# Normalised rows of the two top-k attentions written by ScalarE with a scale and a shift

## The chip, the cores and the metric

The kernel runs on one NeuronCore of a Trainium2 chip. The metric is the device time of one execution in microseconds (us). A core has five engines that run their own instruction streams in order and meet at semaphores: TensorE (PE in the profile), VectorE (DVE), ScalarE (ACT), GpSimd (POOL) and SyncE (SP), which here issues all DMAs.

## The reference

Two decoder layers on x [32, 128, 128] (batch, tokens, features), each of self-attention, cross-attention on a context of the same shape, and a feed-forward stage of 8 experts. After each of the six stages, `x = layernorm(x + stage(x))` without gain and bias. The two stages that the change concerns:

```python
def _layernorm(x, axis=-1, eps=1e-05):
    m = jnp.mean(x, axis=axis, keepdims=True)
    v = jnp.var(x, axis=axis, keepdims=True)
    return (x - m) / jnp.sqrt(v + eps)

# stage 1, L0_attn: 16 heads of 8, relative bias, top 32 of 128 keys
scores = jnp.einsum('bhqd,bhkd->bhqk', q, k) / math.sqrt(D) + pos_bias
thresh = jax.lax.top_k(scores, 32)[0][..., -1:]
weights = softmax(where(scores >= thresh, scores, -inf)) * head_gates
x = _layernorm(x + (weights @ v) @ Wo.T + bo)

# stage 5, L1_xattn: 16 heads of 8, top 64 of 128 keys of the context
scores = jnp.einsum('bhqd,bhkd->bhqk', Q, K) / sqrt(8)
topk_scores, idx = jax.lax.top_k(scores, 64)
x = _layernorm(x + (softmax(topk_scores) @ V[idx]) @ Wo.T + bo)
```

## The kernel before

The six stages run one after the other, each in a block of its own that ends with a barrier; between them x lies in device memory. A stage of attention works through the 32 batches in slots: in slot t each engine handles a different step of the batches t+2 to t-3, so the batches overlap as in a pipeline. A slot has four quads (q = 0 to 3) of four heads. Each engine's order is written out by hand: `slot(t)` in each engine's block lists what it does in quad 0, 1, 2, 3. Stages 1, 2 and 4 share the function `attention`; `topk=32` picks out stage 1, and stages 2 and 4 (`topk=0`) take other branches (`in_parts`). Stage 5 is the function `pivot_attention`.

Both top-k stages end a batch in the same way. TensorE adds projection, bias and residual in the PSUM bank Y (`project_out`, semaphore `y_done`). VectorE takes `bn_stats` and `bn_aggr` of it, which leave mean and variance in `mv` (`stats_ready`). GpSimd computes `var_eps` and `rstd`, the inverse standard deviation (`rstd_ready`). VectorE then writes the normalised row in `apply`: one `tensor_scalar` on Y, minus the mean, times `rstd`, into `x_new` (`x_ready`), and SyncE stores it. The semaphore `x_ready` also lets TensorE write the bank Y for the next batch (`transpose_on`).

Where these steps stand:

- Stage 1 (names `L_attn_...` in the profile up to 900 us). VectorE: statistics of batch t-2 at the start of quad 2 (L961, L963), then the search `top_k` of quad 2, then `apply` (L975) at the start of quad 3, then `top_k` of quad 3. `top_k` is four rounds of MAX8 (L926) with MATCH_REPLACE8 (L935) between them. GpSimd in quad 2: `keep_top` for quad 1 (four comparisons L509 and a product L513), two blocks of keys (L560), then `var_eps` and `rstd` (L566, L568). ScalarE copies scores to SBUF (L819), takes exponentials (L802) and copies transposed weights (L838).
- Stage 5 (`L_xattn_...` from 1900 to 2660 us). VectorE's `step(t, q)` finds the cut between rank 64 and 65 with two MAX8 (L1732, L1759) around a pivot; it places the cut (L1625, a product of two small SBUF tiles) after ordering the scores (L1711). `apply` of batch t-3 (L1692) stands near the end of the step of quad 0, ahead of `settle`, whose sequencer instructions release the cut to GpSimd (`cut_ready`, L1665). `statistics` of batch t-2 (L1685, L1687) ends the step of quad 3. `settle` has a second way: where some row's cut lies over 15 ranks from the pivot, or two values at the cut are closer than 2^-20 of their size, VectorE searches the quad again in full (L1650, L1654). GpSimd per quad: `keep_top` (four comparisons L1346, product L1353) and blocks of keys (L1363), in quad 1 also centred keys (L1359), and in quad 3, between comparisons and product, `inverse_std` (L1368, L1370).

SyncE stores `x_new` in slot order; in stage 5 the load of `o_tok` (L1315) stands behind the store.

Of the kernel before, what the change touches and what calls it, by code (L numbers as in the profile page):

```python
# [17 lines left out]
ALU = mybir.AluOpType  # L18
# [3 lines left out]
P = 128  # L22
# [162 lines left out]
def attention(nc, name, c, x, kv, out, wq, bq, wk, bk, wv, bv, wo, bo, *,  # L185
# [30 lines left out]
    with ExitStack() as ctx:  # L216
# [41 lines left out]
        mv = sb("mv", [P, 2])  # L258
        var_eps = sb("var_eps", [P, 1])
        rstd = sb("rstd", [P, 1])  # L260

        x_bo = sb("x_bo", [P, P])
        x_sum = sb("x_sum", [P, P])
# [98 lines left out]
        step_begun = sem("step_begun")  # L362
        var_ready = sem("var_ready")
        rstd_ready = sem("rstd_ready")
        x_summed = sem("x_summed")
        x_bo_ready = sem("x_bo_ready")
        if in_parts:
# [21 lines left out]
        with nc.Block() as block:  # L389
# [96 lines left out]
            def _(pool):  # L486
# [29 lines left out]
                def slot(t):  # L516
                    for q in range(NQ):
# [45 lines left out]
                        if q == 2 and b.within(NB):  # L563

                            wait(pool, stats_ready, b, 1, 1)
                            pool.tensor_tensor(var_eps[:], mv[:, 1:2], c.eps[:], ALU.add).then_inc(var_ready, 1)  # L566
                            wait(pool, var_ready, b, 1, 1)
                            pool.tensor_tensor(rstd[:], var_eps[:], c.minushalf[:], ALU.pow)\  # L568
                                .then_inc(rstd_ready, 1)

                slots(pool, slot, NB, EARLY)

# [194 lines left out]
            def _(act):  # L767
# [37 lines left out]
                def slot(t):  # L805
                    ahead, prev, prev2 = t.plus(1 + EARLY), t.plus(-1), t.plus(-2)
                    for q in range(NQ):
# [63 lines left out]
                        if q == 2 and scrambled and ahead.within(NB):  # L871
                            wait(act, pick_done, ahead, 4, 2)
                            wait(act, kbd_ready, t, NQ, NQ)
                            act.activation(k32[:], PROJ[:], ACT.Copy).then_inc(picked, 1)
                        if q == 2 and prev.within(NB):
                            wait(act, pv_done, prev, NQ, NQ)
                            wait(act, ot_done, prev2, 1, 1)
                            act.activation(o_raw[:], O[:], ACT.Copy).then_inc(o_copied, 1)
# [8 lines left out]
            def _(dve):  # L887
# [63 lines left out]
                def layer_norm(t, q):  # L951

                    b = t.plus(-2)
                    if q == 2 and b.within(NB):
                        wait(dve, y_done, b, 1, 1)
                        if not add_on_pe:
                            wait(dve, x_bo_ready, b, 1, 1)
                            wait(dve, x_ready, b.plus(-1), 1, 1)
                            dve.tensor_tensor(x_sum[:], Y[:, 0:P], x_bo[:], ALU.add).then_inc(x_summed, 1)
                            wait(dve, x_summed, b, 1, 1)  # L960
                        n = own(dve.bn_stats(stats[:], Y[:, 0:P] if add_on_pe else x_sum[:]))  # L961
                        dve.wait_ge(chain, n)
                        dve.bn_aggr(mv[:], stats[:]).then_inc(stats_ready, 1)  # L963
                    if in_parts:

                        if q == 0 and t.plus(-3).within(NB):
                            apply(t.plus(-3))
                    elif q == 3 and b.within(NB):
                        apply(b)

                def apply(b):

# [156 lines left out]
def pivot_attention(nc, name, c, x, kv, out, wq, bq, wk, bk, wv, bv, wo, bo, *, topk):  # L1129
# [16 lines left out]
    with ExitStack() as ctx:  # L1146
# [56 lines left out]
        mv = sb("mv", [P, 2])  # L1203
        var_eps = sb("var_eps", [P, 1])
        rstd = sb("rstd", [P, 1])
        x_new = sb("x_new", [P, 2, P])

        S = c.banks[0:2]
# [65 lines left out]
        p_ready = sem("p_ready")  # L1274
        var_ready = sem("var_ready")
        rstd_ready = sem("rstd_ready")

        N_WEIGHTS = 4 + 3 + 1
        N_SET_ACT = 2
# [3 lines left out]
        with nc.Block() as block:  # L1283
# [41 lines left out]
            def _(pool):  # L1325
# [40 lines left out]
                def inverse_std(b):  # L1366
                    wait(pool, stats_ready, b, 1, 1)
                    pool.tensor_tensor(var_eps[:], mv[:, 1:2], c.eps[:], ALU.add).then_inc(var_ready, 1)  # L1368
                    wait(pool, var_ready, b, 1, 1)
                    pool.tensor_tensor(rstd[:], var_eps[:], c.minushalf[:], ALU.pow).then_inc(rstd_ready, 1)  # L1370

                def slot(t):
                    ahead, prev2 = t.plus(1), t.plus(-2)
# [140 lines left out]
            def _(act):  # L1514
# [36 lines left out]
                def copy_pT(b, j):  # L1551
# [4 lines left out]
                    wait(act, pv_done, p, NQ, n + 1)  # L1556
                    act.activation(pT[:, j % 2, :, :], PT[:], ACT.Copy).then_inc(pT_ready, 1)

                def slot(t):
                    ahead, ahead2, prev, prev2 = t.plus(1), t.plus(2), t.plus(-1), t.plus(-2)  # L1560
                    for q in range(NQ):
                        exponentials(*quad(t, q, -1))
                        if q == 0 and ahead.within(NB):
# [25 lines left out]
                        if q == 2 and prev2.within(NB):  # L1589
                            wait(act, ont_done, prev2, 1, 1)  # L1590
                            act.activation(oT[:], Y[:, 0:P], ACT.Copy).then_inc(oT_ready, 1)
                        if q == 3 and ahead2.within(NB):
                            wait(act, proj_done, ahead2, 1, 1)
                            act.activation(lin[:, 0, :], PROJ[:, 0:P], ACT.Identity, bias=bq_s[:], scale=scale * TWICE)\
# [10 lines left out]
            def _(dve):  # L1605
# [80 lines left out]
                    dve.wait_ge(chain, n)  # L1686
                    dve.bn_aggr(mv[:], stats[:]).then_inc(stats_ready, 1)  # L1687

                def apply(b):
                    wait_par(dve, stored, b.plus(-2), 16)  # L1690
                    wait(dve, rstd_ready, b, 1, 1)
                    dve.tensor_scalar(x_new[:, b.par, :], Y[:, 0:P], mv[:, 0:1], rstd[:, 0:1],  # L1692
                                      ALU.subtract, ALU.mult).then_inc(x_ready, 1)

                listed = [0]

                def step(t, q):
                    ahead, prev2, prev3 = t.plus(1), t.plus(-2), t.plus(-3)  # L1700
# [55 lines left out]
                    if has_now:  # L1756
                        for h in range(QH):
                            dve.wait_ge(chain, rest[h])
                            listed[0] = own(dve.max(near[:, q % 2, h, 9:17], y[:, h, :]))  # L1759
                    if q == 0 and prev3.within(NB):  # L1760
                        apply(prev3)
                    if has_last:
                        settle(before, j)
                    if q == 3 and prev2.within(NB):
# [569 lines left out]
```

## Time and profile before

| what | value |
|---|---|
| median of 3 runs (lowest, highest) | 2919.75 us (2917.82, 2921.79) |
| the profiled execution | 2923.34 us, its span 2921.6 us |
| busy over the span: DVE, PE, POOL, ACT | 84%, 75%, 70%, 59% |
| stage 1 | up to about 890 us, DVE in 9 tenths of nearly every slice |
| stage 5 | 1900 to 2660 us, DVE and POOL 9 tenths, ACT 8 |

A shares line tells how busy an engine is on the mean of all stages. The change touches two stages with different limits, so the two are read apart: first who waits in each, then the order of time around the instruction that moves.

### The profile page before, as it was taken

The numbers are of one execution on the slowest core, as the hardware profiler recorded it, in microseconds if no ns is written. First come the engines' busy times: TensorE is split into PE (matmuls) and PEld (weight loads), VectorE is DVE, ScalarE is ACT, GpSimd is POOL, SyncE is SP. The second block draws the span as 40 slices with busy tenths as digits, with TensorE's granted clock in tenths as the row PEclk, the third lists the DMA queues.
The fourth block names the chain that finished last, engine by engine and source line by source line (L and its number), as shares of the span: only waits on it lengthen the run. The fifth ranks groups of instructions, "written<-read, shape, count | busy, mean of one in ns | idle before, by whom it ended". The sixth has DMA issues, their size and how long they took to land. (4 is left out here: it accounts for less than half of the span.)

```text
span 2921.6 us, 75130 instructions
## 1 busy us (share of the span) xinstructions
PE 2178.6 (75%) x24633; PEld 1413.8 (48%) x24633; DVE 2456.8 (84%) x10974; ACT 1735.8 (59%) x5608; POOL 2031.5 (70%) x2516
## 2 busy tenths in 40 slices
PE   5766676676666999699987997677776667744998
PEld 2333333333324666577764665345554444423776
DVE  7999999999994998667765887699999999895676
ACT  3444444444434888355545886688888888852444
POOL 5767767776764777455555776599889999864555
PEclk8778777778777999699997999788889998875999
DMA  2000000000002333100004332011111111101000
GB/s 68 7 9 8 9 7 9 8 9 7 9 6 77 116 116 108 34 4 8 8 12 120 109 108 77 16 20 21 21 21 22 21 21 21 20 10 37 4 12 15
DMA packets 223372, 97.68 MB, mean 33 GB/s; under 512 B 89618, under 2 KB 210084, under 8 KB 222884
## 3 DMA queue, kind: packets, MB, share of 16 engines
q1 hardware_dynamic: 222884, 92.06, 11.4%
q8 instruction: 199, 3.26, 0.5%
q14 instruction: 289, 2.37, 0.3%
HBM read 60.51 MB, written 31.47 MB: 31 GB/s over the span
## 5 line engine op out<-in xcount | busy, mean ns | idle before, releaser
L509 POOL TENSOR_SCALAR L_attn_keep<-L_attn_s,L_attn_top 128x128 f32<-128x128 f32 x512 | 299.8, 603 | 227.3 <-DVE L_attn_top L926 227.3
L2131 POOL TENSOR_TENSOR L_ffn_hid_lo<-L_ffn_hid,L_ffn_hid_hi 128x512 fp32r<-128x512 f32 x216 | 278.8, 1291 | 239.9 <-ACT L_ffn_hid_hi L2208 239.7
L1346 POOL TENSOR_SCALAR L_xattn_keep<-L_xattn_s,L_xattn_cut 128x128 f32<-128x128 f32 x512 | 345.6, 691 | 78.6 <-DVEq L1665 78.3
L926 DVE MAX8 L_attn_top<-L_attn_work 128x8 f32<-128x128 f32 x1536 | 340.7, 302 | 0.0
L665 PE MATMUL bank<-ident,L_attn_p 128*128 128x128 f32 x1024 | 180.6, 305 | 207.1 <-POOL L_attn_p L513 207.1
L665 PEld LDWEIGHTS bank<-ident,L_attn_p 128*128 128x128 f32 x1024 | 134.3, 155 | 352.5 <-POOL L_attn_p L513 341.8
L935 DVE MATCH_REPLACE8 L_attn_work<-L_attn_top,L_attn_work 128x128 f32<-128x128 f32 x1024 | 276.6, 300 | 0.0
L2268 DVE TENSOR_TENSOR L_ffn_prod<-L_ffn_silu,bank 128x512 f32<-128x512 f32 x216 | 148.3, 687 | 147.0 <-PE bank L2146 134.4
L2218 ACT ACTIVATE L_ffn_silu<-bank 128x512 f32<-128x512 f32 x216 | 129.1, 598 | 233.1 <-PE bank L2146 231.1
L819 ACT ACTIVATE L_attn_s<-bank 128x512 f32<-128x512 f32 x128 | 76.4, 597 | 268.7 <-PE bank L650 268.7
L1435 PE MATMUL bank<-L_xattn_k_bd,L_xattn_q 128*128 128x512 f32 x256 | 154.0, 686 | 63.1 <-POOL L_xattn_k_bd L1363 33.9
L644 PE MATMUL bank<-L_attn_k_bd,L_attn_q_t 128*128 128x512 f32 x256 | 196.8, 862 | 0.5 <-POOL L_attn_k_bd L560 0.5
L650 PE MATMUL bank<-L_attn_bias_sb,flip 128*128 128x512 f32 x256 | 180.6, 798 | 0.0
L802 ACT ACTIVATE L_attn_p<-bank,L_attn_neg_max 128x128 f32<-128x128 f32 x512 | 147.8, 384 | 53.3 <-DVE L_attn_neg_max L1108 49.7
L802 ACT ACTIVATE L_attn_p<-L_attn_s,L_attn_neg_max 128x128 f32<-128x128 f32 x512 | 162.3, 391 | 28.0 <-DVE L_attn_neg_max L939 28.0
L802 ACT ACTIVATE L_xattn_p<-bank,L_xattn_neg_max 128x128 f32<-128x128 f32 x512 | 147.9, 383 | 51.1 <-DVE L_xattn_neg_max L1108 47.3
L513 POOL TENSOR_TENSOR L_attn_p<-L_attn_p,L_attn_keep 128x512 f32<-128x512 f32 x128 | 162.2, 1268 | 19.9 <-POOL L_attn_keep L509 19.9
L1353 POOL TENSOR_TENSOR L_xattn_p<-L_xattn_p,L_xattn_keep 128x512 f32<-128x512 f32 x128 | 162.8, 1272 | 14.6 <-POOL L_xattn_keep L1346 0.6
L1525 ACT ACTIVATE L_xattn_p<-L_xattn_s,L_xattn_neg_max 128x128 f32<-128x128 f32 x512 | 172.6, 476 | 0.0
L545 POOL TENSOR_TENSOR L_xattn_k_bd<-L_xattn_k_st,quadmask 96x512 fp32r<-96x512 f32 x128 | 130.7, 1042 | 51.8 <-DMA L_xattn_q_st<-L_xattn_parts 51.8
L1451 PE MATMUL bank<-ident,L_xattn_p 128*128 128x128 f32 x512 | 100.8, 329 | 83.3 <-POOL L_xattn_p L1353 81.3
L1535 ACT ACTIVATE L_xattn_v_side<-bank,L_xattn_side 128x128 f32<-128x128 f32 x512 | 148.3, 397 | 19.1 <-DVE L_xattn_side L1619 19.1
(325 smaller groups left out, 7550.0 us busy)
## 6 DMA issues: line engine op xcount, KB each, us to landing
L_xattn_parts<-L_xattn_split SPq DMA_DIRECT2D x32, 256.0 KB, 2.2
L_attn_parts<-L_attn_split SPq DMA_DIRECT2D x32, 256.0 KB, 2.0
L_xattn_k_st<-L_xattn_parts SPq DMA_DIRECT2D x96, 64.0 KB, 1.9
L_xattn_q_st<-L_xattn_parts SPq DMA_DIRECT2D x96, 64.0 KB, 2.0
L_attn_k_st<-L_attn_parts SPq DMA_DIRECT2D x96, 64.0 KB, 1.9
L_attn_q_st<-L_attn_parts SPq DMA_DIRECT2D x96, 64.0 KB, 2.0
x_after<-L_attn_x_new SPq DMA_DIRECT2D x64, 64.0 KB, 1.5
L_xattn_x_tok<-x_after SPq DMA_DIRECT2D x64, 64.0 KB, 1.9
```

The source lines that it names most:

```text
L509: op = pool.tensor_scalar(keep[:, h, :], s_sb[:, j, h, :], least, None, ALU.is_ge)
L513: op = pool.tensor_tensor(p_sb[:, j, :, :], p_sb[:, j, :, :], keep[:], ALU.mult)
L644: mm = pe.matmul(dst, lhs, k_bd[:, b.par, QH * j:QH * j + QH, :], start=True, stop=not added)
L650: mm = pe.matmul(dst, c.flip[:], bias_sb[:, QH * j:QH * j + QH, :], start=False, stop=True)
L665: mm = pe.transpose(PT[j % 2][:, P * h:P * h + P], p_sb[:, j, h, :], c.ident[:])
L802: op = act.activation(p_sb[:, j, h, :], src, ACT.Exp, bias=neg_max[:, j, h:h + 1])
L926: op = dve.max(top8[:, j, h, r, :], src[:, j, h, :])
L935: op = dve.match_replace(out=work[:, j, h, :], in_to_replace=top8[:, j, h, r, :], in_values=(work if r else s_sb)[:, j, h, :], imm_value=T ...
L1346: op = pool.tensor_scalar(keep[:, h, :], s_sb[:, b.par, j, h, :], cut[:, j, h:h + 1], None, ALU.is_ge)
L1353: pool.tensor_tensor(p_sb[:, j, :, :], p_sb[:, j, :, :], keep[:], ALU.mult).then_inc(p_ready, 1)
L1525: op = act.activation(p_sb[:, j, h, :], s_sb[:, b.par, j, h, :], ACT.Exp, bias=neg_max[:, j, h:h + 1])
L2131: pool.tensor_tensor(hid_lo[:, n % 2, :], hid[:, n % 2, :], hid_hi[:, n % 2, :].bitcast(F32), ALU.subtract).then_inc(hid_lo_ready, 1)
```

## The change

In both top-k stages `apply` leaves VectorE for ScalarE. `(y - mean) * rstd` becomes `y * rstd + shift` with `shift = -mean * rstd`, which an activation computes with a per-row scale and bias. GpSimd makes the shift with two more instructions on 128x1 behind `rstd`, the second of which waits for both of the tiles that it reads. In stage 1 ScalarE runs the activation in quad 3 behind its copy of transposed weights, in stage 5 in quad 0 at the same place. VectorE no longer waits for `rstd_ready` or for the store.

```diff
+            shift = sb("shift", [P, 1])
+            mean_neg = sb("mean_neg", [P, 1])
...  GpSimd, stage 1, quad 2 (the same in inverse_std of stage 5)
                             pool.tensor_tensor(rstd[:], var_eps[:], c.minushalf[:], ALU.pow)\
                                 .then_inc(rstd_ready, 1)
+                            if topk:
+                                pool.tensor_scalar(mean_neg[:], mv[:, 0:1], -1.0, None, ALU.mult)\
+                                    .then_inc(rstd_ready, 1)
+                                wait(pool, rstd_ready, b, 2, 2)
+                                pool.tensor_tensor(shift[:], mean_neg[:], rstd[:], ALU.mult).then_inc(shift_ready, 1)
...  ScalarE, stage 1
+                        if topk and q == 3 and prev2.within(NB):
+                            wait_par(act, stored, prev2.plus(-2), 16)
+                            wait(act, shift_ready, prev2, 1, 1)
+                            act.activation(x_new[:, prev2.par, :], Y[:, 0:P], ACT.Identity, bias=shift[:],
+                                           scale=rstd[:]).then_inc(x_ready, 1)
...  VectorE, stage 1
-                    elif q == 3 and b.within(NB):
-                        apply(b)
...  ScalarE, stage 5
+                def apply(b):
+                    wait_par(act, stored, b.plus(-2), 16)
+                    wait(act, shift_ready, b, 1, 1)
+                    act.activation(x_new[:, b.par, :], Y[:, 0:P], ACT.Identity, bias=shift[:], scale=rstd[:])\
+                        .then_inc(x_ready, 1)
...
+                        if q == 0 and prev3.within(NB):
+                            apply(prev3)
...  VectorE, stage 5
-                def apply(b):
-                    wait_par(dve, stored, b.plus(-2), 16)
-                    wait(dve, rstd_ready, b, 1, 1)
-                    dve.tensor_scalar(x_new[:, b.par, :], Y[:, 0:P], mv[:, 0:1], rstd[:, 0:1],
-                                      ALU.subtract, ALU.mult).then_inc(x_ready, 1)
...
-                    if q == 0 and prev3.within(NB):
-                        apply(prev3)
```

## Rows read from the trace of the kernel before

**Rows 1.** Page, busy tenths in 40 slices of 73 us.
```profile
DVE  7999999999994998667765887699999999895676
```

**Rows 2.** Groups by line, 100 to 620 us: shapes, count | busy us, mean ns | idle before.
```profile
L926 DVE MAX8 L_attn_top<-L_attn_work 128x8 f32<-128x128 f32 x936 | 207.0, 300 | 0.0
```

**Rows 3.** L975 from 400 to 460 us: ns min/median/max, first and last start us.
```profile
L975 DVE TENSOR_SCALAR L_attn_x_new<-bank,L_attn_mv,L_attn_rstd x2: 409/410/410, 413.0 to 439.7; 128x128 f32<-128x128 f32 x2
```

**Rows 4.** Timeline of DVE, stage 1: start us, us, instruction; quad with nothing between.
```profile
398.90 0.89 DVE L926 MAX8 L_attn_top<-L_attn_work 128x8 f32<-128x128 f32 x4
399.68 0.88 DVE L926 MAX8 L_attn_top<-L_attn_s 128x8 f32<-128x128 f32 x4
```

**Rows 5.** The same, around L975.
```profile
411.96 0.87 DVE L926 MAX8 L_attn_top<-L_attn_work 128x8 f32<-128x128 f32 x4
412.96 0.41 DVE L975 TENSOR_SCALAR L_attn_x_new<-bank,L_attn_mv,L_attn_rstd 128x128 f32<-128x128 f32 x1
413.28 0.87 DVE L926 MAX8 L_attn_top<-L_attn_s 128x8 f32<-128x128 f32 x4
```

**Rows 6.** Timeline of POOL, stage 1, quads 2 and 3.
```profile
412.01 0.19 POOL L566 TENSOR_TENSOR L_attn_var_eps<-L_attn_mv,eps 128x1 f32<-128x1 f32 x1
412.28 0.57 POOL L568 TENSOR_TENSOR L_attn_rstd<-L_attn_var_eps,minushalf 128x1 f32<-128x1 f32 x1
413.06 2.33 POOL L509 TENSOR_SCALAR L_attn_keep<-L_attn_s,L_attn_top 128x128 f32<-128x128 f32 x4 [0.22 <-DVE L_attn_top L926]
```

**Rows 7.** Timeline of ACT, stage 1, quad 3.
```profile
413.11 0.28 ACT L811 ACTIVATE L_attn_xkT<-bank 128x128 f32<-128x128 f32 x1 [1.25 <-PE bank L591]
415.19 0.60 ACT L819 ACTIVATE L_attn_s<-bank 128x512 f32<-128x512 f32 x1 [1.81 <-PE bank L650]
```

**Rows 8.** L844, an activation with scale and bias: ns min/median/max, first and last start.
```profile
L844 ACT ACTIVATE L_attn_oT<-bank,L_attn_bv_g,L_attn_bcol x32: 457/458/458, 73.8 to 883.7; 128x128 f32<-128x128 f32 x32
```

**Rows 9.** Timeline of DVE, stage 5, the step that holds L1692.
```profile
2303.90 0.30 DVE L1685 BATCH_NORM_STATS2 L_xattn_stats<-bank 128x6 f32<-128x128 f32 x1 [0.88 <-PE bank L1483]
...
2309.70 0.38 DVE L1692 TENSOR_SCALAR L_xattn_x_new<-bank,L_xattn_mv,L_xattn_rstd 128x128 f32<-128x128 f32 x1
2310.01 0.27 DVE L1636 TENSOR_TENSOR L_xattn_pair<-L_xattn_near,bank 128x128 f32<-128x128 f32 x1
2310.21 0.67 DVE L1711 SCALAR_TENSOR_TENSOR L_xattn_y<-L_xattn_v_side 128x512 f32<-128x512 f32 x1
```

**Rows 10.** Timeline of POOL, stage 5, one batch later.
```profile
2309.68 2.82 POOL L1346 TENSOR_SCALAR L_xattn_keep<-L_xattn_s,L_xattn_cut 128x128 f32<-128x128 f32 x4 [0.37 <-DVEq L1665]
...
2324.16 1.26 POOL L1353 TENSOR_TENSOR L_xattn_p<-L_xattn_p,L_xattn_keep 128x512 f32<-128x512 f32 x1
```

**Rows 11.** Timeline of POOL, stage 5, quads 3 and 0.
```profile
2326.40 2.34 POOL L1346 TENSOR_SCALAR L_xattn_keep<-L_xattn_s,L_xattn_cut 128x128 f32<-128x128 f32 x4
2328.70 0.59 POOL L1368 TENSOR_TENSOR L_xattn_var_eps<-L_xattn_mv,eps 128x1 f32<-128x1 f32 x1
...
2329.92 1.27 POOL L1353 TENSOR_TENSOR L_xattn_p<-L_xattn_p,L_xattn_keep 128x512 f32<-128x512 f32 x1
...
2334.44 0.61 POOL L1346 TENSOR_SCALAR L_xattn_keep<-L_xattn_s,L_xattn_cut 128x128 f32<-128x128 f32 x1 [2.25 <-DVEq L1665]
```

**Rows 12.** Timeline of DVE over the same stretch.
```profile
2327.91 0.30 DVE L1685 BATCH_NORM_STATS2 L_xattn_stats<-bank 128x6 f32<-128x128 f32 x1 [1.95 <-PE bank L1483]
...
2330.32 0.89 DVE L1625 TENSOR_TENSOR bank<-L_xattn_signs,L_xattn_side 128x4 f32<-128x4 f32 x1
```

**Rows 13.** POOL, four comparisons whose second meets L1711 (DVE row below).
```profile
2370.59 2.54 POOL L1346 TENSOR_SCALAR L_xattn_keep<-L_xattn_s,L_xattn_cut 128x128 f32<-128x128 f32 x4
```

**Rows 14.** DVE, L1711 at that time.
```profile
2370.69 0.80 DVE L1711 SCALAR_TENSOR_TENSOR L_xattn_y<-L_xattn_v_side 128x512 f32<-128x512 f32 x1
```

**Rows 15.** Timeline of ACT, stage 5, quad 1, behind the place of the new activation.
```profile
2312.62 0.60 ACT L1569 ACTIVATE L_xattn_q<-bank 128x512 f32<-128x512 f32 x1 [0.48 <-PE bank L1417]
```

**Rows 16.** Waits, 1950 to 2640 us: us in total, times, longest us.
```profile
POOL L_xattn_keep L1346 <- DVEq L1665: 69.4, 57, 19.5
```

More of the change, by code:

```diff
@@ L364, in attention @@
         rstd_ready = sem("rstd_ready")
+        shift_ready = sem("shift_ready")
         x_summed = sem("x_summed")
@@ L569, in slot @@
                                 .then_inc(rstd_ready, 1)
+                            if topk:
+                                pool.tensor_scalar(mean_neg[:], mv[:, 0:1], -1.0, None, ALU.mult)\
+                                    .then_inc(rstd_ready, 1)
+                                wait(pool, rstd_ready, b, 2, 2)
+                                pool.tensor_tensor(shift[:], mean_neg[:], rstd[:], ALU.mult).then_inc(shift_ready, 1)
                 slots(pool, slot, NB, EARLY)
@@ L1205, in pivot_attention @@
         rstd = sb("rstd", [P, 1])
+        shift = sb("shift", [P, 1])
+        mean_neg = sb("mean_neg", [P, 1])
         x_new = sb("x_new", [P, 2, P])
@@ L1276, in pivot_attention @@
         rstd_ready = sem("rstd_ready")
+        shift_ready = sem("shift_ready")
         N_WEIGHTS = 4 + 3 + 1
@@ L1370, in inverse_std @@
                     pool.tensor_tensor(rstd[:], var_eps[:], c.minushalf[:], ALU.pow).then_inc(rstd_ready, 1)
+                    pool.tensor_scalar(mean_neg[:], mv[:, 0:1], -1.0, None, ALU.mult).then_inc(rstd_ready, 1)
+                    wait(pool, rstd_ready, b, 2, 2)
+                    pool.tensor_tensor(shift[:], mean_neg[:], rstd[:], ALU.mult).then_inc(shift_ready, 1)
                 def slot(t):
@@ L1557, in copy_pT @@
                     act.activation(pT[:, j % 2, :, :], PT[:], ACT.Copy).then_inc(pT_ready, 1)
+                def apply(b):
[3 more added lines that the diff above has]
+                        .then_inc(x_ready, 1)
                 def slot(t):
-                    ahead, ahead2, prev, prev2 = t.plus(1), t.plus(2), t.plus(-1), t.plus(-2)
+                    ahead, ahead2, prev, prev2, prev3 = (t.plus(n) for n in (1, 2, -1, -2, -3))
                     for q in range(NQ):
@@ L1687, in statistics @@
                     dve.bn_aggr(mv[:], stats[:]).then_inc(stats_ready, 1)
-                def apply(b):
-                    wait_par(dve, stored, b.plus(-2), 16)
-                    wait(dve, rstd_ready, b, 1, 1)
-                    dve.tensor_scalar(x_new[:, b.par, :], Y[:, 0:P], mv[:, 0:1], rstd[:, 0:1],
-                                      ALU.subtract, ALU.mult).then_inc(x_ready, 1)
                 listed = [0]
                 def step(t, q):
-                    ahead, prev2, prev3 = t.plus(1), t.plus(-2), t.plus(-3)
+                    ahead, prev2 = t.plus(1), t.plus(-2)
                     now, last, soon = (t, q), quad(t, q, -1), quad(t, q, 1)
```

## Prediction

> **What bounds the kernel now.** The busy tenths of the page say where to look: VectorE is at 9 tenths through the whole of stage 1 and again through stage 5 (slices 27 to 36 of 40) [rows 1]. The edit saves VectorE work in both, so the question is for each stage whether VectorE is what the others wait for, or only busy.
>
> Stage 1. The groups by line show the search's MAX8, 936 of them, with 0.0 us of idle time before them [rows 2]; its inputs are always there, and VectorE never rests. GpSimd waits for it before its comparisons [rows 6], and ScalarE waits for TensorE by over 1 us at a time [rows 7]. So stage 1 lasts as long as VectorE's list of work, and what leaves the list shortens it. One batch takes 26.7 us (413.0 to 439.7) [rows 3]; 30 of the 32 run at that pace.
>
> Stage 5. Here I followed the waits back through the timelines. VectorE's step of quad 0 starts with the statistics, which waited 0.88 us for TensorE [rows 9]. It releases the cut, and GpSimd starts its comparisons at 2309.68 [rows 10]: 5.78 us later. GpSimd then works without a gap to the end of the product at 2325.42 [rows 10]: 15.74 us. TensorE transposes and projects, and the next statistics start at 2327.91 after a wait of 1.95 us [rows 12]: 2.49 us. The sum, 24.0 us, is one batch, and the chain is closed: VectorE 5.8, GpSimd 15.7, TensorE 1.4 to 2.5. The instruction that goes is not on it. GpSimd's comparisons start 0.02 us before it does [rows 9, 10]: the sequencer had sent `cut_ready` while the MAX8s still ran. What comes after it on VectorE, quads 1 to 3, ends in the wait for TensorE. Followed through 24 batches, this chain holds L1692 in 2.
>
> **The change, stage 1.** Where nothing stands between two quads, the next MAX8 starts 0.78 us after the last group began [rows 4]. With L975 between it is 1.32 us (411.96 to 413.28) [rows 5]. The difference, 0.54 us, is the instruction (0.31 of pitch) and a wait of some 0.2 for `rstd`, which ends at 412.85 [rows 5, 6]. Both go: 30 x 0.54 = 16.2 us off. The lower bound is the pitch alone, should the wait turn up elsewhere: 30 x 0.31 = 9.3 us.
>
> What is added lies beside this. On GpSimd: an operation on 128x1 takes 0.19 us, and one that waits for it starts 0.27 us after it began [rows 6]. I price `mean_neg` with its wait at 0.27 and `shift` at 0.14 more, 0.41 us. The trace has no `tensor_scalar` of this size, so the bounds are 0.3 and 1.3, the latter if both cost what a `var_eps` of 0.59 us with its gap of 0.08 does [rows 11]; I take 0.5. GpSimd's next comparisons, queued behind, then start at about 413.3 or a little later instead of 413.06 [rows 6]. It waits for VectorE again a quad later, so the delay ends there, and TensorE's next work on those weights has slack before it waits for `o_n`. On ScalarE: an activation with scale and bias takes 458 ns [rows 8], about 0.05 more than L975. It waits for `shift` to about 413.3; behind it stand the copy of x, which sat idle 1.25 us and moves from 413.1 to about 413.8, and the copy of scores at 415.19, which TensorE releases [rows 7]. Cost nothing; if that cover were gone, VectorE would wait for scores, 4 us further on. No table load is due: the function Identity with scale and bias is already in this stage's mix [rows 8]. On SP, the store of x waits 0.4 us longer, and the load behind it is for the slot after next. At the drain of the stage nothing hides the chain: +0.5 us. Stage 1: -15.7 us.
>
> **The change, stage 5.** Four terms.
> (a) L1692 itself: 0.31 us of pitch (2309.70 to 2310.01) [rows 9], off the chain in all but about 2 batches: -0.6 us; if it were always on it, 31 x 0.31 = -9.6.
> (b) GpSimd's comparisons are slowed by L1711. Four of them take 2.34 us undisturbed [rows 11], and 2.82 in quad 0, where L1711 starts 0.53 us after them [rows 9, 10]; where it starts 0.10 us after them they take 2.54 [rows 13, 14]. With L1692 gone L1711 comes 0.31 us earlier, at about +0.2. These four are on the chain. I take -0.2 in the 22 batches of this kind, -4.4 us, and +0.28 in the 9 where L1711 now stands at +0.8 and would move to +0.5: +2.5. Bounds: -0.48 and +0.1 a batch.
> (c) `mean_neg` and `shift`, 0.5 us, come between comparisons and product of quad 3, off the chain, but ahead of the block of keys and the comparisons of quad 0. The slack there is 0.37 us in some 10 batches [rows 10] and 0.9 to 2.25 in the others [rows 11]: 10 x 0.13 = +1.3 us.
> (d) In 9 of 28 batches, the first at 2040.8 and the last at 2614.1 us, the product L1353 starts 2.01 us after the statistics (2329.92 against 2327.91) and VectorE's L1625 at 2.41; it then takes 0.89 us, to the product's end, instead of 0.15 [rows 11, 12]. That is 0.75 us on the chain. The new instructions move the product to 2.01 + 0.5, behind L1625, which then runs free: 9 x -0.75 = -6.8 us. But the margin is thin: with an addition below 0.40 the collision stays and lasts longer. I take two thirds, -4.5 us.
> With +0.5 for the drain: -0.6 - 4.4 + 2.5 + 1.3 - 4.5 + 0.5 = -5.2 us.
>
> The rows say that VectorE and GpSimd exclude each other for whole instructions: L1625 ends 0.02 us after GpSimd's product does [rows 11, 12]. The Trainium skill, SBUF — State Buffer, SBUF: two separate sides, states it as a rule: the port pair that the two share is an exclusive lock, which a VectorE operation with two SBUF inputs needs and L1692, whose tensor comes from PSUM, would not. By that rule alone the two added GpSimd operations are two more holders of the lock, and (d) could go either way; that is in the first rival.
>
> ScalarE in stage 5: the activation comes before exponentials and a copy that sat idle 0.48 us for TensorE [rows 15]; its pitch of 0.3 to 0.46 fits in. The exponentials end 0.4 later, and their product comes some 5 us after that. On SP the load of `o_tok` waits behind the store, which moves by about 1 us; TensorE wants it 10 us later.
>
> **The sum.** -15.7 - 5.2 = -20.9 us against the profiled run's 2923.34 us, 2902.4. The median of the runs lies 3.6 us lower, at 2919.75; the same change there gives 2898.9, and I say 2899.
>
> **The rivals.**
> Forecast, 2893 to 2906, chance 0.62.
> (1) Nothing in stage 5: the chain finds another 0.3 us of wait in each batch, or the lock falls badly, and (b) to (d) end between 0 and +8 us: 2904 to 2912. For it: the chain of stage 5 has three engines within 10% of it, so each is ready to take over. Chance 0.16.
> (2) The rounding changes the work. `y * rstd + shift` rounds otherwise than `(y - mean) * rstd`, stage 1's result differs in the last bits, and stage 5 decides by the data whether to search a quad in full. There is one such quad now, worth 19.5 us of GpSimd's waiting [rows 16]. Carrying the reference in double precision, I find it: a row of batch 29 with 80 scores above the pivot, which no rounding moves. But two rows (batches 5 and 26) have cuts 1.8 and 1.4 units of 2^-20 apart, where below 1 triggers a search, and noise of single precision behind stage 1 moves them by about 1 unit. An extra search gives -20.9 + 20 = about 2919, no change. Chance 0.12.
> (3) Slower: GpSimd becomes the bound of stage 5. Its chain in [rows 10] has no gap but the 0.37 us. If the additions cost more than the slack (0.37 to 2.25 us, mean about 1.2 [rows 10, 11]) by 0.7 us a batch, 30 batches eat the 20.9 us; that takes 1.9 us for two operations on 128x1, against 1.3 as the dearest bound. With one extra search besides, 0.1 us is enough. 2926 or more. Chance 0.04.
> (4) It doesn't do all it says: stage 1's wait reappears, 0.31 a batch instead of 0.54, or more comes off stage 5 since VectorE is the bound there (a): 2906, or 2885 to 2892. Chance 0.06.
>
> **How the numbers follow.** The likeliest is 2899. The range takes in the forecast, the first rival nearly whole, and the better side of (4): 2888 to 2913; left out are (2), (3) and edges, under 0.2. A measurement of this kernel can tell about 0.2%, 5.8 us, from no change, which puts the border at 2913.9: faster 0.83, within 0.2% 0.12 (rival 2 and the edge of 1), slower 0.05.
>
> **What would show it.** In stage 1: a batch of 26.15 us instead of 26.7, MAX8 0.78 us after MAX8 at every quad 3, no idle time on VectorE. In stage 5: still statistics waiting for TensorE, now by 0.3 us more, batches of 23.4 us on the mean instead of about 24, L1625 at 0.15 us in quad 0, GpSimd's waits for `cut_ready` in quad 0 shorter by 0.5. L1650 x32 means one full search, x64 two. It would be wrong if VectorE showed waits in stage 1, if L1625 still took 0.9 us or more, or if GpSimd's waits in quad 0 were gone.

## The result, and the profile after

The changed kernel takes 2905.19 us, the median of 6 runs (2902.44 to 2907.53), the kernel before on the same chip 2921.29 (6 runs): a ratio of 0.9941, 95% interval 0.9927 to 0.9956. That is 16 us off, where 20.9 were forecast; it lies in the predicted range of 2888 to 2913. The changed kernel measured a second time gave 2908.88 and 0.9959 (`changed_again` below). The profiled execution took 2903.95 us with a span of 2902.2, against 2923.34 and 2921.6. In those two traces stage 1's end accounts for 10 us; the rest is spread over stages that the edit does not touch and over stage 5, and it takes the experiments to say what of that is the change.

First the page's tenths of VectorE and the search of stage 1 (groups by line, 100 to 620 us), which answer to [rows 1] and [rows 2].

```profile
DVE  7999999999984999667755887699999999995666
```

```profile
L940 DVE MAX8 L_attn_top<-L_attn_work 128x8 f32<-128x128 f32 x948 | 204.1, 275 | 0.0
```

VectorE is full in stage 1 as before, and 948 instead of 936 of the MAX8 fit into the same 520 us. Next is the activation that writes the rows in stage 1, and the same batch's neighbours: the statistics by their line from 160 to 830 us, then three timelines (start us, us, instruction, idle time before).

```profile
L887 ACT ACTIVATE L_attn_x_new<-bank,L_attn_shift,L_attn_rstd x32: 453/458/458, 92.7 to 876.8; 128x128 f32<-128x128 f32 x32
...
L975 DVE BATCH_NORM_STATS2 L_attn_stats<-bank x26: 272/280/286, 164.2 to 823.0; 128x6 f32<-128x128 f32 x26
```

```profile
407.77 0.56 POOL L572 TENSOR_TENSOR L_attn_rstd<-L_attn_var_eps,minushalf 128x1 f32<-128x1 f32 x1
408.32 0.24 POOL L575 TENSOR_SCALAR L_attn_mean_neg<-L_attn_mv 128x1 f32<-128x1 f32 x1
408.64 0.19 POOL L578 TENSOR_TENSOR L_attn_shift<-L_attn_mean_neg,L_attn_rstd 128x1 f32<-128x1 f32 x1
408.80 2.39 POOL L513 TENSOR_SCALAR L_attn_keep<-L_attn_s,L_attn_top 128x128 f32<-128x128 f32 x4
```

```profile
408.93 0.46 ACT L887 ACTIVATE L_attn_x_new<-bank,L_attn_shift,L_attn_rstd 128x128 f32<-128x128 f32 x1 [2.03 <-POOL L_attn_shift L578]
409.29 0.27 ACT L820 ACTIVATE L_attn_xkT<-bank 128x128 f32<-128x128 f32 x1
409.44 0.60 ACT L828 ACTIVATE L_attn_s<-bank 128x512 f32<-128x512 f32 x1
```

```profile
407.46 0.86 DVE L940 MAX8 L_attn_top<-L_attn_work 128x8 f32<-128x128 f32 x4
408.24 0.85 DVE L940 MAX8 L_attn_top<-L_attn_s 128x8 f32<-128x128 f32 x4
...
410.04 0.35 DVE L953 TENSOR_SCALAR L_attn_neg_max<-L_attn_top 128x4 f32<-128x4 f32 x1
410.31 0.48 DVE L940 MAX8 L_attn_top<-L_attn_work 128x8 f32<-128x128 f32 x2
```

The first two rows are the boundary of quad 3: 408.24 - 407.46 = 0.78 us, where L975 stood before. The 25 periods from 164.2 to 823.0 make a batch 26.35 us, where it was 26.70 [rows 3] and 26.15 was forecast. The two additions cost GpSimd 408.80 - 408.32 = 0.48 us (0.5 forecast), the activation 0.46 us. What had no place in the forecast is L953, which negates a quad's maxima from SBUF to SBUF. It starts at 410.04 and VectorE's next instruction follows only 0.27 us later, where in the kernel before it always followed in 0.07 to 0.10 (one case, L939 there):

```profile
415.09 0.33 DVE L939 TENSOR_SCALAR L_attn_neg_max<-L_attn_top 128x4 f32<-128x4 f32 x1
415.16 0.88 DVE L926 MAX8 L_attn_top<-L_attn_work 128x8 f32<-128x128 f32 x4
```

A comparison of GpSimd had begun just before 410.04, as the row of that comparison alone shows:

```profile
409.98 0.63 POOL L513 TENSOR_SCALAR L_attn_keep<-L_attn_s,L_attn_top 128x128 f32<-128x128 f32 x1
```

In stage 5, one batch on GpSimd and the rows of VectorE that it meets:

```profile
2407.00 0.24 POOL L1386 TENSOR_SCALAR L_xattn_mean_neg<-L_xattn_mv 128x1 f32<-128x1 f32 x1
2407.32 0.19 POOL L1388 TENSOR_TENSOR L_xattn_shift<-L_xattn_mean_neg,L_xattn_rstd 128x1 f32<-128x1 f32 x1
2407.47 1.29 POOL L1368 TENSOR_TENSOR L_xattn_p<-L_xattn_p,L_xattn_keep 128x512 f32<-128x512 f32 x1
2408.72 1.04 POOL L1378 TENSOR_TENSOR L_xattn_k_bd<-L_xattn_kc,groupmask 128x512 f32<-128x512 f32 x1
2410.49 2.58 POOL L1361 TENSOR_SCALAR L_xattn_keep<-L_xattn_s,L_xattn_cut 128x128 f32<-128x128 f32 x4 [0.73 <-DVEq L1691]
2413.22 1.28 POOL L1368 TENSOR_TENSOR L_xattn_p<-L_xattn_p,L_xattn_keep 128x512 f32<-128x512 f32 x1
```

```profile
2404.98 0.30 DVE L1711 BATCH_NORM_STATS2 L_xattn_stats<-bank 128x6 f32<-128x128 f32 x1 [1.28 <-PE bank L1501]
...
2407.46 0.15 DVE L1651 TENSOR_TENSOR bank<-L_xattn_signs,L_xattn_side 128x4 f32<-128x4 f32 x1
...
2413.51 1.01 DVE L1651 TENSOR_TENSOR bank<-L_xattn_signs,L_xattn_side 128x4 f32<-128x4 f32 x1
```

The product now starts 2.49 us after the statistics instead of 2.01 [rows 11, 12]. `place_cut` (L1651, before L1625) slips in ahead of it in 0.15 us, where [rows 12] had 0.89. But in quad 1 it meets the next product and takes 1.01 us. The comparisons of quad 0 take 2.58 us in place of 2.82 [rows 10].

VectorE's waits over 600 us of stage 5 that hold no full search (us in total, times, longest), the kernel before and then the changed one, and GpSimd's likewise:

```profile
DVE L_xattn_stats L1685 <- PE bank L1483: 20.7, 18, 2.0
...
POOL L_xattn_keep L1346 <- DVEq L1665: 40.9, 49, 2.3
```

```profile
DVE L_xattn_stats L1711 <- PE bank L1501: 17.3, 21, 1.4
...
POOL L_xattn_keep L1361 <- DVEq L1691: 30.6, 43, 2.2
```

GpSimd's wait shrinks by 10 us, about what the additions put in its way (25 x 0.48 = 12), and VectorE's wait for the statistics falls by 3.4 us, where the prediction had it grow by 0.3 us a batch.

### The profile page after: what moved, and what is told of

The parts are those of the page before. It is cut to its first block and busy times, and to the rows that moved or that the text cites. A ratio compares the mean times of both kernels' runs of the same rounds, so it can differ in the third digit from the quotient of the medians.

```text
span 2902.2 us, 75262 instructions
## 1 busy us (share of the span) xinstructions
PE 2182.1 (75%) x24633; PEld 1417.8 (49%) x24633; DVE 2440.5 (84%) x10910; ACT 1760.3 (61%) x5672; POOL 2052.7 (71%) x2644
## 5 line engine op out<-in xcount | busy, mean ns | idle before, releaser
L1361 POOL TENSOR_SCALAR L_xattn_keep<-L_xattn_s,L_xattn_cut 128x128 f32<-128x128 f32 x512 | 339.5, 679 | 63.0 <-DVEq L1691 62.4
L940 DVE MAX8 L_attn_top<-L_attn_work 128x8 f32<-128x128 f32 x1536 | 330.7, 275 | 0.0
L949 DVE MATCH_REPLACE8 L_attn_work<-L_attn_top,L_attn_work 128x128 f32<-128x128 f32 x1024 | 270.1, 273 | 0.0
L811 ACT ACTIVATE L_attn_p<-L_attn_s,L_attn_neg_max 128x128 f32<-128x128 f32 x512 | 162.4, 391 | 20.9 <-DVE L_attn_neg_max L953 20.9
```

What stands on the lines that cost most here:

```text
L811: op = act.activation(p_sb[:, j, h, :], src, ACT.Exp, bias=neg_max[:, j, h:h + 1])
L940: op = dve.max(top8[:, j, h, r, :], src[:, j, h, :])
L949: op = dve.match_replace(out=work[:, j, h, :], in_to_replace=top8[:, j, h, r, :], in_values=(work if r else s_sb)[:, j, h, :], imm_value=T ...
L1361: op = pool.tensor_scalar(keep[:, h, :], s_sb[:, b.par, j, h, :], cut[:, j, h:h + 1], None, ALU.is_ge)
```

## The experiments

All ratios are against runs of the kernel before on the same chip, whose medians were 2921.29 us for `changed`, 2921.79 for `stage1_only`, `stage5_only`, `one_shift` and `pad_stage1`, 2921.43 for `stage5_dve_kept` and the two repeats, and 2923.12 for the rest; the first row is a measurement of its own. The last three columns are of the one profiled execution: the last `x_new` of stage 1, the first and last of stage 5, the span.

| kernel | median us (runs) | ratio, 95% interval | stage 1 last | stage 5 first, last | span |
|---|---|---|---|---|---|
| before | 2919.75 (3) | 1 | 887.0 | 1927.5, 2660.3 | 2921.6 |
| changed | 2905.19 (6) | 0.9941, 0.9927 to 0.9956 | 876.8 | 1913.6, 2638.3 | 2902.2 |
| stage1_only | 2904.15 (4) | 0.9937, 0.9920 to 0.9953 | 873.9 | 1913.3, 2641.6 | 2902.2 |
| stage5_only | 2921.02 (10) | 0.9999, 0.9986 to 1.0013 | 887.8 | 1929.6, 2659.7 | 2923.7 |
| one_shift | 2904.49 (4) | 0.9934, 0.9918 to 0.9951 | 872.9 | 1912.2, 2640.4 | 2901.6 |
| pad_stage1 | 2904.43 (4) | 0.9933, 0.9916 to 0.9949 | 872.5 | 1914.8, 2639.1 | 2902.8 |
| stage1_one_shift | 2907.03 (5) | 0.9944, 0.9931 to 0.9958 | 872.8 | 1914.2, 2644.9 | 2905.7 |
| stage5_no_adds | 2905.18 (5) | 0.9939, 0.9925 to 0.9952 | 875.2 | 1913.6, 2641.3 | 2904.6 |
| stage5_dve_three | 2911.32 (5) | 0.9964, 0.9950 to 0.9977 | 876.4 | 1920.2, 2652.7 | 2913.5 |
| stage5_gpsimd_four | 2910.38 (5) | 0.9961, 0.9948 to 0.9975 | 878.4 | 1917.1, 2649.5 | 2908.6 |
| stage5_dve_kept | 2912.10 (12) | 0.9964, 0.9953 to 0.9976 | 876.0 | 1914.9, 2642.9 | 2906.1 |
| changed_again | 2908.88 (7) | 0.9959, 0.9943 to 0.9974 | 875.2 | 1912.9, 2640.2 | 2902.4 |
| one_shift_again | 2905.44 (6) | 0.9939, 0.9921 to 0.9958 | 872.9 | 1914.0, 2641.7 | 2903.1 |

**Which stage gives the gain.** Two kernels, each with one half of the change: `stage1_only` keeps stage 5 as it was, `stage5_only` keeps stage 1.

```diff
 # stage1_only, stage 5: also without mean_neg and shift
-                        if q == 0 and prev3.within(NB):      # ScalarE
-                            apply(prev3)
+                    if q == 0 and prev3.within(NB):          # VectorE
+                        apply(prev3)
```

> The edit in stage 1 alone; stage 5 as before. The trace of the changed kernel has stage 1's batch at 26.36 us against 26.70 (10 us off the stage) and some 8 us off stage 5. If the stages add: this kernel is 10 to 12 us faster than the one before (stage 1's last store at about 877 us, stage 5 unchanged at 733 us from first to last store). Rival: the stages don't add, since the data or the clock of TensorE link them; then stage 5's length moves by more than 3 us here although its code is the old one.

> The edit in stage 5 alone. If the stages add: 5 to 8 us faster than before, stage 1's batch at 26.70 us, stage 5 from first to last store 725 us against 733. The forecast had 5.2 us for this stage from four terms. Rival: the 8 us seen in stage 5 are the phase in which TensorE's clock fell in that one execution, and the timed runs show 0 to 3 us.

Measured: stage 1's half alone gives 0.9937, as much as the whole; stage 5's half 0.9999, with an interval of 4 us to either side. To that accuracy the gain is stage 1's. In `stage1_only` the sign named for the rival did come: its stage 5, of the old code, took 728.3 us against 732.8. In `stage5_only` the statistics of stage 5 keep their pace (25 of them, so 24 periods; the kernel before first):

```profile
L1685 DVE BATCH_NORM_STATS2 L_xattn_stats<-bank x25: 268/299/300, 1945.4 to 2519.4; 128x6 f32<-128x128 f32 x25
```

```profile
L1699 DVE BATCH_NORM_STATS2 L_xattn_stats<-bank x25: 268/299/300, 1946.5 to 2520.5; 128x6 f32<-128x128 f32 x25
```

574.0 us both times, 23.92 a batch.

**Why stage 1 gave 0.35 us a batch and not 0.54.** Theory: L953 runs into the start of a GpSimd comparison, which the longer GpSimd step has moved there; it is a matter of phase. Rival: GpSimd's load itself. `one_shift` makes the shift with one instruction (less load), `pad_stage1` adds a third (more load).

```diff
 # one_shift, both stages
-    pool.tensor_scalar(mean_neg[:], mv[:, 0:1], -1.0, None, ALU.mult).then_inc(rstd_ready, 1)
-    wait(pool, rstd_ready, b, 2, 2)
-    pool.tensor_tensor(shift[:], mean_neg[:], rstd[:], ALU.mult).then_inc(shift_ready, 1)
+    wait(pool, rstd_ready, b, 1, 1)
+    pool.tensor_scalar(shift[:], mv[:, 0:1], rstd[:, 0:1], -1.0, ALU.mult, ALU.mult).then_inc(shift_ready, 1)
 # pad_stage1, stage 1 alone, behind the shift
+    pool.tensor_tensor(spare[:], c.eps[:], c.minushalf[:], ALU.add)
```

> Changed kernel, but the shift made by one GpSimd instruction (mean times rstd times -1) instead of two, the same values. Theory (lock): in stage 1, quad 3, the small tensor_scalar that negates the maxima (L953) arrives 0.05 us after a GpSimd comparison has begun and holds VectorE for 0.27 us instead of 0.07; with GpSimd 0.2 us earlier it arrives some 0.25 us into the comparison, where no such stall was seen, and stage 1's batch is 26.16 us instead of 26.36: 6 us faster than the changed kernel in stage 1, and 0 to 2 us in stage 5. Rival (load): VectorE is slower in stage 1 because GpSimd and ScalarE have more to do; then half of the additions gone gives a batch of 26.26 us at best.

> Changed kernel with one more small GpSimd instruction (an addition of two constants on 128x1, its result unused) behind the shift in stage 1. Theory (lock): it moves the comparisons of quad 3 by about 0.16 us, so L953 arrives at another point of a comparison and the stall goes although GpSimd has more to do: batch 26.16 us, about 6 us faster than the changed kernel. Rival (load): a little more load, the batch at 26.36 us or more.

Both end stage 1 about 4 us earlier than the changed kernel, the one with more load too. The statistics of stage 1 by their line, `one_shift` and `pad_stage1`, then of `one_shift` the two instructions of VectorE and the comparison that they meet:

```profile
L974 DVE BATCH_NORM_STATS2 L_attn_stats<-bank x26: 300/314/327, 164.4 to 818.6; 128x6 f32<-128x128 f32 x26
```

```profile
L977 DVE BATCH_NORM_STATS2 L_attn_stats<-bank x26: 300/320/332, 164.2 to 818.0; 128x6 f32<-128x128 f32 x26
```

```profile
408.51 0.20 DVE L952 TENSOR_SCALAR L_attn_neg_max<-L_attn_top 128x4 f32<-128x4 f32 x1
408.62 0.86 DVE L939 MAX8 L_attn_top<-L_attn_work 128x8 f32<-128x128 f32 x4
```

```profile
408.32 0.60 POOL L513 TENSOR_SCALAR L_attn_keep<-L_attn_s,L_attn_top 128x128 f32<-128x128 f32 x1
```

654.2 and 653.8 us over 25 periods, 26.17 and 26.15 us a batch: the forecast number. The negation now comes 0.19 us into the comparison instead of 0.06, and the next MAX8 follows after 0.11 instead of 0.27. In the changed kernel 27 of 30 batches have a pause of 0.2 us, in `stage1_only` 13 (its batches alternate between 26.15 and 26.34 us), in these two none. The load falls as the cause, and the place of the negation within the comparison is shown to be what counts. It does not decide alone: over the seven kernels with the same stage 1 as the changed one the pauses number 13, 14, 19, 20, 21, 27 and 28, and `stage1_only` has batches with and without a pause at the same 0.04 to 0.05 us into the comparison. What sets the number in one execution is not shown.

**A combination of the two findings.** `stage1_one_shift` has stage 1 of `one_shift` and stage 5 of the kernel before.

> The edit of stage 1 alone, with the shift made by one GpSimd operation instead of two (minus the mean times rstd); stage 5 as it was before. Theory: stage 1's batches are 26.16 us (the maxima's negation no longer meets the start of a GpSimd comparison) instead of 26.36 in the changed kernel, and stage 5's edit is worth nothing, so this is 3 to 5 us faster than the changed kernel by the profiled span: about 2901 us, ratio 0.993 to the kernel before. Rival, stage 5's edit is worth the 5.2 us that were forecast: this one is then no faster than the changed kernel, 2905 or more, though its stage 1 ends 4 to 6 us earlier.

Stage 1 did as expected (batches of 26.17 us, its last row at 872.8), but the whole did not follow: 0.9944, no faster than the changed kernel. The rival does not follow either, since `stage5_only` gave nothing. The experiment does not tell the two apart: the other stages vary by more (below).

**Stage 5, engine by engine.** Three kernels on the changed one: three VectorE instructions at the old place of the normalisation; four small GpSimd instructions behind the shift; no additions on GpSimd at all, which leaves the mean out of stage 5's rows.

```diff
 # stage5_dve_three, end of the step of quad 0
+    for i in range(3):
+        dve.tensor_scalar(spare[:, i, :], SMALL[:, 0:P], c.eps[:, 0:1], c.minushalf[:, 0:1], ALU.subtract, ALU.mult)
 # stage5_gpsimd_four, behind shift
+    for i in range(4):
+        pool.tensor_tensor(spare[:, i:i + 1], c.eps[:], c.minushalf[:], ALU.add)
 # stage5_no_adds
-    pool.tensor_scalar(mean_neg[:], mv[:, 0:1], -1.0, None, ALU.mult).then_inc(rstd_ready, 1)
-    pool.tensor_tensor(shift[:], mean_neg[:], rstd[:], ALU.mult).then_inc(shift_ready, 1)
-    wait(act, shift_ready, b, 1, 1)
-    act.activation(x_new[:, b.par, :], Y[:, 0:P], ACT.Identity, bias=shift[:], scale=rstd[:]).then_inc(x_ready, 1)
+    wait(act, rstd_ready, b, 1, 1)
+    act.activation(x_new[:, b.par, :], Y[:, 0:P], ACT.Identity, bias=c.eps[:, 0:1], scale=rstd[:]).then_inc(x_ready, 1)
```

> The changed kernel with three VectorE tensor_scalars from PSUM into a tile that nobody reads, at the place in stage 5 where the normalisation stood (one of them would undo its removal, two more make it longer). Theory, VectorE is off the chain there: no more than +4 us on the whole, statistics still wait for TensorE, by less (about 0.7 us less at quad 0 to 3), and GpSimd's comparisons of quad 0 take about as long as before. Rival, VectorE is the bound of stage 5 there: three pitches of 0.31 us in 31 batches, +29 us, or +10 for the one that the change removed and +19 for the others.

> The changed kernel with four more GpSimd operations on 128x1 behind the shift of stage 5, 0.19 us each, 0.76 us a batch. Theory, the slack before the comparisons of quad 0 is about 0.65 us on the mean and is all that GpSimd has: most of the batches lose 0.1 to 0.5 us, +5 to +12 us in all, and GpSimd no longer waits before quad 0. Rival, GpSimd has its time to spare elsewhere in the batch: within 2 us of the changed kernel. Rival, GpSimd is the bound of every batch and the change's own two operations already cost what they last: +24 us, 0.76 in each of 31 batches.

> The changed kernel without the two added GpSimd operations in stage 5: ScalarE's activation there takes a constant for its bias, so this leaves the mean out of the normalised rows of stage 5. It is the removal from VectorE by itself. Forecast of the prediction: against the changed kernel GpSimd's wait before quad 0 is 0.4 us longer, worth -1.3 us; the product starts 2.0 to 2.5 us after the statistics and place_cut behind it again lasts to its end in quad 0 in some 9 batches, +4.5 us. Theory after the first runs: the collisions only move between quad 0 and quad 1, and the whole is within 3 us of the changed kernel. Rival, the additions are what eats the gain of the removal: 5 us or more faster than the changed kernel.

Of `stage5_dve_three` one of the groups of three, the `place_cut` of quad 1 behind it, VectorE's waits over 600 us, and its statistics by their line; of `stage5_gpsimd_four` GpSimd's waits over 600 us and VectorE's statistics:

```profile
2325.56 1.02 DVE L1783 TENSOR_SCALAR L_xattn_spare<-bank,eps,minushalf 128x128 f32<-128x128 f32 x3
...
2328.76 1.10 DVE L1652 TENSOR_TENSOR bank<-L_xattn_signs,L_xattn_side 128x4 f32<-128x4 f32 x1
```

```profile
DVE L_xattn_stats L1712 <- PE bank L1502: 6.5, 18, 0.9
```

```profile
L1712 DVE BATCH_NORM_STATS2 L_xattn_stats<-bank x25: 268/299/300, 1960.5 to 2536.9; 128x6 f32<-128x128 f32 x25
```

```profile
POOL L_xattn_keep L1362 <- DVEq L1694: 17.5, 29, 1.4
```

```profile
L1714 DVE BATCH_NORM_STATS2 L_xattn_stats<-bank x25: 268/299/300, 1957.2 to 2535.2; 128x6 f32<-128x128 f32 x25
```

And the statistics of the changed kernel:

```profile
L1711 DVE BATCH_NORM_STATS2 L_xattn_stats<-bank x25: 269/299/300, 1954.5 to 2524.5; 128x6 f32<-128x128 f32 x25
```

That is (2524.5 - 1954.5) / 24 = 23.75 us a batch, and the same code had 23.92 in `stage5_only`, so a difference is known to no better than 0.17. The three VectorE instructions, a pitch of 3 x 0.31 = 0.93 us, make it (2536.9 - 1960.5) / 24 = 24.02 us, 0.27 or 0.10 more: at most three tenths of what they last, 3 to 8 us over 31 batches. The theory had 4, the rival 29. The run adds more than it was meant to: by moving VectorE's work it also puts `place_cut` of quad 1 into the product of GpSimd in 28 of 29 batches (1.1 us each, as in the row), so its cost is not that of the three alone. The statistics still wait, 6.5 us in place of 17.3. The four GpSimd instructions, 4 x 0.19 = 0.76 us, make it 24.08, 0.33 or 0.16 more (43% or 21%), 5 to 10 us, inside the 5 to 12 expected, and GpSimd's waits fall from 30.6 to 17.5 us. By the ratios the two cost 6.7 and 5.8 us against the changed kernel's first measurement and 1.5 and 0.6 against its second, so the sizes are rough; that neither is near its full length is not. No engine bounds stage 5 alone, and what is given to one counts for a tenth to a half. `stage5_no_adds` equals the changed kernel's first measurement (0.9939 and 0.9941) and is 3.7 us below its second by the medians, 5.8 by the ratios, so the times do not rule out its rival's 5 us; the traces do not show them, since its stage 5 took 727.7 us from first to last `x_new` and the changed code 724.3 to 730.1. In it `place_cut` is slow 12 times in quad 0 and 7 times in quad 1, against 4 and 7 in the changed kernel: the forecast of that count was right, its price was not.

**What the removal in stage 5 is worth, and whether the better stage 1 reaches the end.** `stage5_dve_kept` has one instruction in place of three; `changed_again` and `one_shift_again` are the two kernels once more, side by side.

> The changed kernel with one VectorE tensor_scalar from PSUM, into a tile that nobody reads, put back at the place in stage 5 where the normalisation stood: the two GpSimd operations without the removal. If the slopes of the two earlier runs hold (three such instructions cost 6.7 us, 0.93 us a batch, so a quarter of what they last), one costs 2 to 3 us, which timing hardly resolves. Theory of the prediction, comparisons of quad 0 depend on when the ordering starts: they take 2.76 us again instead of 2.65. Rival, VectorE is the bound there: +9.6 us.

> The changed kernel itself, on the same chip as the next one. Stage 1: most batches 26.36 us. Its stage 5 from first to last store was 724.6 us in the first trace; if that is the property of the code it is 724 to 726 again, and if executions differ by what phase the engines fall into it is anywhere from 724 to 731.

> The changed kernel with the shift made by one GpSimd operation in both stages. Stage 1: every batch 26.16 us, 5.4 us less than the changed kernel over 27 batches, less about 1 us at the drain. Theory, nothing takes it back: 3 to 5 us faster than the changed kernel on the same chip. Rival, the later stages take it back (first stores of the last stage came as late as in the changed kernel last time): the same within 2 us.

Stage 1 of `changed_again` has 20 pauses and a last row at 875.2, fewer and earlier than the first time; its stage 5 took 727.3 us, so the 724.7 of the first trace is no property of the code. `stage5_dve_kept` is 3.2 us above `changed_again` by the medians and 1.5 by the ratios, in line with the 2 to 3 expected and not with 9.6, though the intervals overlap. The ordering starts 0.58 us after the comparisons there and they take 2.80 us; in `changed_again` 0.40 and 2.66 (means over 26 batches from the timelines). `one_shift_again` is 3.4 us faster than `changed_again` by the medians and 5.8 by the ratios, of which stage 1's last row, 872.9 against 875.2, shows 2.3; the pair before had 0.7 and 2, and 3.9 at stage 1's last row. The intervals overlap here too. It is the better version by a small and unproven margin, about what the 20 or 27 pauses of 0.2 us are worth.

**Parts that no edit touches.** Old code of stage 5 ran from first to last `x_new` in 732.8, 728.3 and 730.7 us, the changed code in 724.7, 727.3, 730.1 and 724.3 (table). Each group has 4 to 6 us of spread, and one pair of traces could have shown anything from +2 to -8.5; the first pair showed -8.1. So the changed code is 4 us shorter on the mean, where 5.2 were forecast, but the two groups overlap. Most of it is given back in stage 6. From the last `x_new` to the end it took 261.3 us before and 263.9 after. The stretches from 5 us behind that last row show where (us, PE busy and instructions, granted clock, DMA share, GB/s), kernel before first:

```profile
2665.30:2675.30 10.00, 7.06 (x35) 0.60 0.69 210
2675.30:2685.30 10.00, 8.78 (x63) 0.74 0.00 0
2685.30:2695.30 10.00, 0.00 (x0) 0.50 0.00 0
```

```profile
2643.30:2653.30 10.00, 6.42 (x30) 0.57 0.68 210
2653.30:2663.30 10.00, 10.00 (x59) 0.60 0.00 0
2663.30:2673.30 10.00, 2.27 (x11) 0.50 0.00 0
```

Much the same matmuls run at a granted clock of 0.60 in the second stretch, mostly the lower level of 1.2 GHz, where it was 0.74 before, and 11 of them are left over for the third. This goes with stage 5's code and not with the one execution: the three kernels with the old stage 5 end 261.3, 260.6 and 260.8 us after the last `x_new` and leave no matmul for the third stretch; the four with the changed one (`changed`, `stage5_only`, `pad_stage1`, `changed_again`) end after 263.9, 264.0, 263.7 and 262.2 and leave 7 to 13. That is 2.5 us on the mean, so the two effects of stage 5's edit leave some 1.5 us, which agrees with `stage5_only`. Two more kernels with the activation, `stage5_dve_kept` and `stage5_no_adds`, end after 263.2 and 263.3. `one_shift` and its repeat have the activation too and yet end like the kernel before (261.2 and 261.4, with 0.74 and 0.76 in the second stretch, then none), as do `stage5_dve_three` (260.8) and `stage5_gpsimd_four` (259.1). What makes the clock come later in the others is not shown.

Stages 2 to 4, from the last `x_new` of stage 1 to the first of stage 5, took between 1036.8 and 1043.8 us in the thirteen traces, though no run edits them. This too is part of what two spans differ by: `stage1_only` is 19.4 us shorter than the kernel before, of which 13.1 are stage 1, 1.1 stages 2 to 4, 4.5 the old stage 5 and 0.7 stage 6.

## Why the prediction was right or wrong

**Stage 1, -15.7 forecast.** The mechanism was right: VectorE's list is the stage, the boundary of quad 3 is now 0.78 us as at [rows 4], the instruction and its wait are gone, and nothing waits for ScalarE. The additions (0.48 for 0.5), the activation (0.46) and the drain (last statistics to last row 1.52 us before and 2.0 after, for +0.5) were priced well. The step that failed is "What is added lies beside this": GpSimd's additions were followed through its semaphores alone, and judged free since its delay ends a quad later. They reach VectorE without a semaphore, by moving a comparison under L953: 27 x 0.20 = 5.4 us in that trace, and less in other executions of the same code (13 to 28 pauses). 30 x 0.35 = 10.5 less the drain is what the last row of stage 1 shows, 10.2. Where the phase falls otherwise (`one_shift`, `pad_stage1`) the forecast of 26.15 holds to 0.02 (in `one_shift_again` to 0.05), and stage 1 ends 14 us earlier than before.

**Stage 5, -5.2 forecast.** Alone it gives 0.0 us with an interval of about 4 to either side, so the term was mis-sized for the kernel's time, and the outcome is the first rival's "Nothing in stage 5". Between stage 5's own rows the traces have 4 us off on the mean, near the forecast though within their spread; what the prediction left out is stage 6, which is 2.5 us longer behind the changed stage 5. By its parts:
(a) Off the chain: right in kind. The rival of 9.6 us falls with `stage5_dve_three`, but "off the chain in all but about 2 batches" may be too strong, since 0.93 us of such instructions, with the collisions that they bring, cost 0.10 to 0.27 us a batch.
(b) The comparisons of quad 0: 2.76 to 2.65 us on the mean, -0.11 where -1.9 / 31 = -0.06 was forecast. Better than forecast in that trace; it is 2.66 in `changed_again`.
(c) The slack before quad 0 shrank from 1.11 to 0.66 us on the mean. "0.9 to 2.25 in the others" made the additions free there; in `stage5_gpsimd_four` GpSimd's time counts at 21 to 43% even so, which makes 31 x 0.48 x 0.21 to 0.43 = 3 to 6 us, an estimate, for the 1.3 forecast. `stage5_no_adds`, the direct test of (c) and (d) together, shows no such cost between stage 5's rows: 727.7 us without the additions, 726.6 on the mean with them, so the additions give some 1 us where 3.2 were forecast (+1.3 and -4.5), within the spread. Which of the two terms is off by more stays open.
(d) The collision. In `stage5_only` slow `place_cut`s in quad 0 fall from 9 to 2 as forecast, and those in quad 1 rise from 6 to 8, since the product of quad 0 moved as well; the excess over 0.15 us sums to 11.9 us before and 10.5 there. "L1625, which then runs free" was true for the quad that was looked at. The thin margin was seen rightly: with the shorter addition of `one_shift` (407.15 - 406.82 = 0.33 us) quad 0 has 11 and 12 of them.

**The rest.** 15.7 forecast for stage 1 and 10 in its trace, 5.2 forecast for stage 5 and about 0 by itself, yet 16 measured for 20.9 forecast: `changed_again` gave 0.9959, which is 12 us. In the first pair of traces stages 2 to 4, which no term covers, were 3.7 us shorter. So it is partly luck that the first measurement came within 5 us of the sum: its 2905.19 lies at the edge of the forecast's own 2893 to 2906, and the repeat's 2908.88 lies outside it, in the first rival's 2904 to 2912. A single comparison of medians is not good for more than a few microseconds here. The rounding rival did not come: L1676 stands at x28 and x4, one full search as before, and all thirteen traces have one. VectorE has no wait in stage 1, so the fourth rival's reappearing wait is not there, though its time (2906) is near what came out: another 0.2 us took the place of the one removed.

## What to carry to other kernels

Work moved to an engine with time to spare still has a place in time, and VectorE's small SBUF instructions feel when a GpSimd instruction starts: after such a change, compare the pitch of every instruction of the bounding engine, not only its waits. Where two or three engines are close to bounding a stage, work added to one costs a part of its length (0.93 us of VectorE's 0.10 to 0.27 here, 0.76 us of GpSimd's 0.16 to 0.33), and work taken from one may gain nothing. A stage's length in one trace varies by several microseconds without any edit, so a term of that size needs a kernel that has it alone and more than one trace of it; and a stage that is shorter can leave the next one longer.

## What the runs showed of the hardware that was not expected

The negation L953, 128x4 in SBUF, often holds VectorE when it starts just after a GpSimd comparison of 0.60 us. Over the thirteen traces of stage 1, with its start counted from the comparison's start: at 0.03 to 0.06 us VectorE's next instruction follows after 0.26 to 0.29 us in 136 of 178 cases and after 0.07 to 0.10 in the other 42; at 0.16 to 0.18 after 0.12 to 0.15; at 0.20 to 0.22 after 0.09 to 0.11; from 0.24 on always after 0.07. Where there is a pause the two add up to some 0.31 us. What tells the 42 from the 136 is not shown. A late start is not free of the comparison either: in the row at 415.09 the negation's own record is 0.33 us long and most of those that start at 0.28 to 0.35 last until the comparison ends, but the next instruction does not wait for them. That is unlike the collisions of stage 5, where `place_cut` lasts until GpSimd's product ends and holds what follows [rows 11, 12]. The Trainium skill, SBUF — State Buffer, SBUF: two separate sides, has the shared port pair held for the whole instruction by whoever starts first; the product agrees, while the comparison was seen to hold VectorE for no more than the first half of its length.
